# Nine expert weight sets split once during the second attention, kept on the chip, and used by blocks of 128 rows

### What is the reference?

```python
def _L1_ffn_ref(x, gate_w, base_wgu, base_wd, exp_wgu, exp_wd):
    xt = x.reshape(-1, H)                        # 2048 x 256
    base_y = _swiglu_mlp(xt, base_wgu, base_wd, I)   # I = 704: silu(x@wg) * (x@wu) @ wd
    logits = xt @ gate_w                         # 8 experts
    probs = jax.nn.softmax(logits.astype(jnp.float32), axis=-1)
    topw, topi = jax.lax.top_k(probs, TOP_K)     # TOP_K = 2
    topw = topw / jnp.sum(topw, axis=-1, keepdims=True)
    cw = jnp.zeros((T, E), x.dtype).at[jnp.arange(T)[:, None], topi].add(topw)
    out = base_y
    for e in range(E):
        ye = _swiglu_mlp(xt, exp_wgu[e], exp_wd[e], I)
        out = out + cw[:, e:e + 1] * ye
    return out.reshape(orig_shape)
```

### What was edited?

During the second attention, 16 pieces of 2448 columns are loaded in float32, split by ScalarE (high) and GpSimd (low) at the end of each tile's step, and stored as bf16 halves to DRAM: together all nine weight sets. The last stage loads the halves once, about 2.2 MB for each set, into one buffer that keeps all nine. Blocks and base units have 128 rows in place of 256: 39 blocks and 16 base units, 12 of them ahead of the blocks. TensorE finds a block's weights by a register that holds the expert's column. A unit's up still takes 66 matmuls, of 128 columns now in place of 256; its down takes 17 for its 128 rows, in place of 18, since the last 64 rows of the hidden layer are stacked, high over low, into one full chunk. ScalarE's and VectorE's operations take two chunks at once. To make room, the routing's tables lie where experts 6 and 7 go, and the blocks' buffers lie in the part of `xT` that the first 12 base units have used; so the first slots are fetched, and the last weight set behind them, when those units' up is done.

```diff
...
-SB = 256
+SB = 128
...
+WORDS1 = W1 + (HF1 + 1) * D
+CW = (E1 + 1) * WORDS1 // NT
...
+        self.split = nc.dram_tensor("expert_words", (2, P, (E1 + 1) * WORDS1), BF16).ap()
...
-    UP, DOWN = W1, W1 + HF1 * D
-    WORDS = W1 + HF1 * D + D
+    WORDS, SPAN = WORDS1, 2 * WORDS1
 
     def __init__(self, nc, ctx, K):
...
+        self.split = K.split
+        self.b = ctx.enter_context(nc.sbuf_tensor("w1_b", [P, (E1 + 1) * self.SPAN], BF16))
+        self.base_loaded, self.loaded = K.sem("w1_base_loaded"), K.sem("w1_loaded")
+
+    def load(self, eng, e, sem):
+        dst = self.b[:, e * self.SPAN:(e + 1) * self.SPAN].rearrange("p (h n) -> p h n", h=2)
+        eng.dma_start(dst, self.split[:, :, e * self.WORDS:(e + 1) * self.WORDS].rearrange("h p n -> p h n")).then_inc(sem, 16)
+
+    def columns(self, i):
+
+        return [((half * HF1 + c) * P) for half in range(2) for c in (2 * i, 2 * i + 1)] if i < 2 else [4 * P, 2 * HF1 * P, (HF1 + 4) * P]
...
+            def fetch(a):
+                wait(sp, low_ready, a.t - 1)
+                sp.dma_start(whole[:, a.b, :], ins["f1_words"][:, ds(a.t * CW, CW)]).then_inc(whole_loaded[a.b], 16)
+
+            def store(a):
+                sp.wait_ge(low_ready, a.t + 1)
+                for hl in range(2):
+                    sp.dma_start(K.split[hl, :, ds(a.t * CW, CW)], halves[:, a.b, hl, :]).then_inc(halves_stored[a.b], 16)
+
+            def step(a):
+                store(a)
+                fetch(a.at(2))
+            fetch(tile(0))
+            fetch(tile(1))
+            over(sp, 0, NT - 2, step)
+            store(tile(NT - 2))
+            store(tile(NT - 1))
+            for b in range(2):
+                sp.wait_ge(halves_stored[b], 32 * (NT // 2))
...
+                low_half(a)
+
+            def low_half(a):
+                pool.wait_ge(high_ready, a.t + 1)
+                pool.tensor_tensor(out=halves[:, a.b, 1, :], in0=whole[:, a.b, :], in1=halves[:, a.b, 0, :], op=ALU.subtract).then_inc(low_ready, 1)
...
+                if now:
+                    high_half(p)
+
+            def high_half(a):
+                act.wait_ge(whole_loaded[a.b], a.turn * 16 + 16)
+                wait(act, halves_stored[a.b], a.turn * 32)
+                act.activation(halves[:, a.b, 0, :], whole[:, a.b, :], ACT.Copy).then_inc(high_ready, 1)
...
-    HU = 6
+    HU = 12
...
+        xr_rows = xT[:, 0, 0, 0:4 * RW].rearrange("p (b n) -> p b n", b=2)
+        xr = xT[:, 0, 0, 0:4 * RW].bitcast(F32).rearrange("p (b n) -> p b n", b=2)
+        xg = xT[:, 0, 1, 0:4 * D].rearrange("p (b h c m) -> p b h c m", b=2, h=2, c=DC)
+        y = xT[:, 1, 0, 0:4 * D].bitcast(F32).rearrange("p (b d) -> p b d", b=2)
...
+        ps_u = [[ps(f"u{b}{i}") for i in range(NU)] for b in range(2)]
+        ps_d, ps_m = ps("d"), ps("m")
+        ps_t = ps_m[:, :].bitcast(BF16)
...
-            weights.load(sp, E1, 0)
+            weights.load(sp, E1, weights.base_loaded)
+            for e in range(E1 - 2):
+                weights.load(sp, e, weights.loaded)
             sp.wait_ge(S["expert_ready"], 1)
+            weights.load(sp, E1 - 2, weights.loaded)
+            sp.wait_ge(S["sent"], 16 * 2 * NT)
+            sp.wait_ge(S["up_ps"], HU * NU)
 
             def fetch(n):
                 b = n.t - HU
-                expert = sp.value_load(plan.expert[0:1, ds(b, 1)], min_val=0, max_val=E1 - 1)
-                use = b + 1
-                wait(sp, weights.low_down, use - 1)
-                wait(sp, weights.high_down, use - 1)
-                weights.load(sp, expert, 1 - n.b)
-                if isinstance(n.t, int) and n.t == HU:
-                    sp.wait_ge(S["sent"], 16 * 2 * NT)
                 wait(sp, S["t_ps"], b - 1)
                 wait(sp, S["dest_ready"], b - 1)
-                sp.dma_start(xr[:, n.b, :, :], slots[ds(b * SB, SB), :].rearrange("(p a) m -> p a m", a=TU)).then_inc(xr_loaded[n.b], 16)
-            blocks(sp, fetch)
+                sp.dma_start(xr[:, n.b, :], slots[ds(b * SB, SB), :]).then_inc(xr_loaded[n.b], 16)
+            fetch(tile(HU))
+            fetch(tile(HU + 1))
+            weights.load(sp, E1 - 1, weights.loaded)
+            blocks(sp, fetch, HU + 2)
...
-            over(pool, 0, NT // 2, low)
-            weights.take_low_up(pool, 0, 0, 2, 1)
-            over(pool, NT // 2, NT, low)
-            weights.take_low_down(pool, 0, 0, 2)
+            over(pool, 0, NT, low)
...
+                pool.indirect_dma_start(out=outs[:, :], out_offset=bass.IndirectOffsetOnAxis(ap=dest[:, n.k % 4:n.k % 4 + 1], axis=0),
+                                        in_=y[:, n.b, :], in_offset=None).then_inc(sent_out[n.b], 16)
+            blocks(pool, send, per=4)
...
-            def up(n, x, slot):
-                for c in range(NH):
-                    q, bank = n.t * NH + c, (n.k * NH + c) % 4
-                    wait(pe, S["hf_ready"], q - 3)
-                    for half in range(2 if c < HF1 else 1):
-                        col = (half * HF1 + c) * P if c < HF1 else 2 * HF1 * P
+            def expert(n):
+
+                pe.reg_load(place[n.b], plan.expert[0:1, ds(n.t - HU, 1)])
+
+            def expert_at(n):
+                return pe.snap(place[n.b], min_val=0, max_val=(E1 - 1) * weights.SPAN)
+
+            def up(n, x, at):
+
+                wait(pe, S["hf_ready"], (n.t - 1) * NU)
+                K.hold(pe)
+                for i in range(NU):
+                    for j, col in enumerate(weights.columns(i)):
                         parts = [(wh, xh, kc) for wh, xh in ((0, 0), (1, 0), (0, 1)) for kc in range(DC)]
-                        for i, (wh, xh, kc) in enumerate(parts):
-                            w0 = kc * 2 * HID1 + col
-                            last = pe.matmul(ps_u[bank][:, half * SB:(half + 1) * SB], wb[:, slot, wh, w0:w0 + P], x(xh, kc),
-                                             start=(i == 0), stop=(i == len(parts) - 1))
+                        for m, (wh, xh, kc) in enumerate(parts):
+                            last = pe.matmul(ps_u[n.b][i][:, j * SB:(j + 1) * SB],
+                                             words[:, ds(at + (wh * weights.WORDS + kc * 2 * HID1 + col), P)], x(xh, kc),
+                                             start=(m == 0), stop=(m == len(parts) - 1))
                     last.then_inc(S["up_ps"], 1)
 
-            def down(n, slot):
+            def down(n, at):
                 pe.wait_ge(S["hb_high"], n.t + 1)
                 pe.wait_ge(S["hb_low"], n.t + 1)
-                wait(pe, S["y_ready"], n.t - 1)
-                for a in range(TU):
-                    parts = [(hh, wh, c) for hh, wh in ((0, 0), (1, 0), (0, 1)) for c in range(NH)]
-                    for i, (hh, wh, c) in enumerate(parts):
-                        w, w0 = (P, W1 + c * D) if c < HF1 else (HT1, DOWN)
-                        last = pe.matmul(ps_d[n.b][:, a * D:(a + 1) * D], hb[0:w, n.b, hh, c, a * P:(a + 1) * P],
-                                         wb[0:w, slot, wh, w0:w0 + D], start=(i == 0), stop=(i == len(parts) - 1))
+                wait(pe, S["y_ready"], n.t)
+                parts = [(hh, wh, c) for hh, wh in ((0, 0), (1, 0), (0, 1)) for c in range(HF1)] + [(0, 0, HF1), (0, 1, HF1)]
+                for m, (hh, wh, c) in enumerate(parts):
+                    last = pe.matmul(ps_d[:, 0:D], hb[:, n.b, hh, c, :], words[:, ds(at + (wh * weights.WORDS + W1 + c * D), D)],
+                                     start=(m == 0), stop=(m == len(parts) - 1))
                 last.then_inc(S["down_ps"], 1)
...
             def up_block(n):
-                b = n.t - HU
-                pe.wait_ge(weights.low_up, b + 2)
-                pe.wait_ge(S["xg_ready"], b + 1)
-                up(n, lambda hl, kc: xg[:, n.b, hl, kc, :], n.b)
+                pe.wait_ge(S["xg_ready"], n.t - HU + 1)
+                up(n, lambda hl, kc: xg[:, n.b, hl, kc, :], expert_at(n))
+
+            def down_block(n):
+                down(n, expert_at(n))
...
             transposes(tile(HU))
+            down_base(tile(HU - 1))
+            pe.wait_ge(weights.loaded, 16 * E1)
+            expert(tile(HU))
             up_block(tile(HU))
             transposes(tile(HU + 1))
-            down(tile(HU - 1), 2)
 
             def step(n):
 
+                expert(n)
                 up_block(n)
                 transposes(n.at(1))
-                down_block(n.at(-1), 1 - n.b)
+                down_block(n.at(-1))
...
-            over(act, 0, NT // 2, gate)
-            for kc in range(DC):
-                weights.take_high_up(act, 0, 2, 1, kc)
-            over(act, NT // 2, NT, gate)
-            weights.take_high_down(act, 0, 2)
+            over(act, 0, NT, gate)
...
+            def silus(n):
+                for i in range(NU):
+                    q = n.t * NU + i
+                    act.wait_ge(S["up_ps"], q + 1)
+                    wait(act, S["hf_ready"], q - NU + 1)
```

(179 more changed lines are left out.)

108 lines of the change are left out of this document (30 added, 78 removed).

### What does the profiler show before the change?

The page is one execution under the profiler, slowest core; times in us unless marked ns, Lnnn a source line. Parts: engine busy times, 40 slices in busy tenths (PEclk is TensorE's granted clock), DMA queues, the critical chain, the costliest instruction groups (busy, mean ns, idle before and its releaser), DMA issues. The chain is left out here.

```text
span 1690.2 us, 28938 instructions
## 1 busy us (share of the span) xinstructions
PE 1460.3 (86%) x9639; PEld 1163.9 (69%) x9639; DVE 1131.1 (67%) x2363; ACT 746.4 (44%) x1351; POOL 765.8 (45%) x424
## 2 busy tenths in 40 slices
PE   3998898979998887765889888888768999999997
PEld 2887777879997554442667666676756677777775
DVE  7999992766664369885877877777536354444445
ACT  3666665511111236562434334343243366666661
POOL 0000000233331039983545354544242769999980
PEclk9999999989997798977999999999958999999999
DMA  4233330000000212437000000000011355565534
GB/s 202 105 145 149 131 130 0 0 1 1 0 0 18 86 42 100 139 84 146 1 1 1 0 0 0 0 0 1 0 52 40 137 217 196 208 225 205 194 137 162
DMA packets 53475, 137.59 MB, mean 81 GB/s; under 512 B 13568, under 2 KB 38496, under 8 KB 47264
## 3 DMA queue, kind: packets, MB, share of 16 engines
q1 hardware_dynamic: 49664, 126.45, 21.7%
q0 software_dynamic: 3744, 10.29, 1.7%
HBM read 118.15 MB, written 18.58 MB: 81 GB/s over the span
## 5 line engine op out<-in xcount | busy, mean ns | idle before, releaser
L2143 PE MATMUL g_u<-g_xg,w_b 128*128 128x256 bf16 x1518 | 172.5, 275 | 1.2 <-POOL w_b L1233 1.2
L1639 POOL TENSOR_TENSOR b_fold<-b_feat 128x1024 f32<-128x1024 f32 x32 | 75.1, 2347 | 215.0 <-ACT b_feat L1679 215.0
L2143 PEld LDWEIGHTS g_u<-g_xg,w_b 128*128 128x128 bf16 x1518 | 147.9, 99 | 22.2 <-POOL w_b L1233 1.4
L2155 PE MATMUL g_d<-w_b,g_hb 128*128 128x256 bf16 x1116 | 162.5, 275 | 0.0
L447 PE MATMUL ps_mean<-x,diag 128*128 128x256 f32 x512 | 119.7, 394 | 45.7 <-ACT diag L406 45.7
L2319 DVE TENSOR_TENSOR g_hf<-g_silu,g_u 128x256 f32<-128x256 f32 x186 | 75.8, 420 | 119.3 <-ACT g_silu L2260 119.0
L1753 PE MATMUL b_ps_f<-wb,b_xb 128*128 128x512 bf16 x576 | 140.2, 391 | 12.6 <-POOL b_xb L1651 10.3
L447 PEld LDWEIGHTS ps_mean<-x,diag 128*128 128x128 f32 x512 | 99.8, 197 | 64.9 <-ACT diag L406 45.9
L2155 PEld LDWEIGHTS g_d<-w_b,g_hb 128*128 128x128 bf16 x1116 | 94.5, 97 | 64.4 <-issue 39.1
L1395 POOL TENSOR_TENSOR h<-h,e_rnd 128x512 f32<-128x512 f32 x64 | 133.3, 2118 | 8.2 <-ACT e_rnd L1451 8.0
L1233 POOL TENSOR_TENSOR w_b<-w_f,w_b 128x2816 bf16<-128x2816 f32 x24 | 132.7, 5528 | 5.5 <-ACT w_b L1218 5.5
(11 more groups left out here) (258 smaller groups left out, 3368.6 us busy)
## 6 DMA issues: line engine op xcount, KB each, us to landing
w_f<-in_f_up SPq DMA_DIRECT2D x24, 1408.0 KB
x<-in_x SPq DMA_DIRECT2D x16, 2048.0 KB, 7.7
w_f<-in_f_down SPq DMA_DIRECT2D x24, 640.0 KB
e_grow<-gates SPq DMA_DIRECT2D x8, 1024.0 KB, 4.7
g_xr<-slots SPq DMA_DIRECT2D x23, 260.0 KB, 6.9
slots<-zero SPq DMA_DIRECT2D x1, 5888.0 KB, 23.1
w_f<-expert_outputs SPq DMA_DIRECT2D x8, 512.0 KB, 8.2
e_wu_f<-in_f_up SPq DMA_DIRECT2D x8, 352.0 KB, 5.3
```

Source lines behind the costliest of these rows:

```text
L1639: pool.tensor_tensor(out=fold[:, j, :, :], in0=f[:, :, 0:half], in1=f[:, :, half:F1], op=ALU.add).then_inc(S["folded"], 1)
L2143: last = pe.matmul(ps_u[bank][:, half * SB:(half + 1) * SB], wb[:, slot, wh, w0:w0 + P], x(xh, kc), start=(i == 0), stop=(i == len(parts) ...
L2155: last = pe.matmul(ps_d[n.b][:, a * D:(a + 1) * D], hb[0:w, n.b, hh, c, a * P:(a + 1) * P], wb[0:w, slot, wh, w0:w0 + D], start=(i == 0), ...
```

### How fast was the old version?

| what | value |
|---|---|
| time, median of 3 runs | 1688.79 us (1688.7 to 1692.04) |
| the profiled execution's own time | 1691.95 us |
| its span in the trace | 1690.2 us |
| mean granted TensorE clock | 0.943 |
| busy share: PE, PEld, DVE, ACT, POOL | 86%, 69%, 67%, 44%, 45% |
| last stage, 1239 to 1690 us: TensorE busy | 423 of 451 us |
| of it 1352 to 1663 us, the 23 blocks and what surrounds them | 310.8 of 311 us, clock 0.99, 189 GB/s from DMA |

### What was expected?

TensorE was taken to bound the last stage, so the pace of 128-column matmuls counted. Units -46 us, gate -6, last weight set +8 and second attention +8 gave -36 us: 1653 us, between 1615 and 1720.

### Did it help?

New time over old: 1.067, so slower.

The changed kernel takes 1804.34 us (median of 4 runs) against 1690.01 us for the kernel before in the same comparison: a ratio of 1.067, with a 95% interval of 1.065 to 1.069. It is slower by 114 us; 36 us faster was forecast. The profiled execution's span is 1803.5 us, against 1690.2 before.

The account below looks back on a forecast made before the run.

Parts of the forecast that it names:

- the sum: Whole kernel: -46 us in the units, -6 in the gate, +8 for the last weight set, +8 in the second attention: -36 us.
- Second attention: Low half fits GpSimd's 9.37 us idle time; its start on VectorE's last pass costs half a us per tile, 8 us.
- Pace of 128 columns: Last stage: matmuls in long series with register addresses take 62 ns, 4.1 us for 66; 75 ns or more: one in four.
- The strongest way to be slower: Last stage: weight loads no longer hide behind shorter matmuls, or register arithmetic paces them alike; stage about 85 us longer, near 1774.
- Its second form: Last stage: register arithmetic paces the matmuls as unhidden weight loads would, 6.5 us for 66 and 8.4 us a unit.
- the row of the loads: Profile row giving weight loads 99 ns each; used to price 66 of them at 6.5 us.
- The down without its 64-row loads: Last stage: 64-row loads cost 1.26 us of a 5.08 us down; without them 128 rows cost 1.9 us.
- The saving forecast for the units: Last stage: 348 us after against 394 before, 46 us less, chiefly from 7,040 rows instead of 7,936 and the downs.
- The wait for the last weight set: Ahead of the first block: TensorE waits for 2.2 MB, some 11 us, instead of for a split; 8 us more in all.
- The 1720 us estimated from that figure: Whole kernel: at the skill's 81 ns per 128-column matmul, units would take 415 us and the kernel about 1720 us.

### Why was the prediction wrong?

The main cause of the 114 us is two terms of the sum that were priced far too low. GpSimd's new operation, the subtraction that makes the low bf16 halves of the weights, was put ahead of a pass of VectorE that TensorE waits for, which made the second attention 84 us longer. And addresses formed from a register set TensorE's pace in the blocks, which took 336.8 us where the 23 larger ones took 297.7 and 252 were forecast (39 x 6.45). Starting the low half later, with nothing else changed, brought the kernel from 1804.3 to 1732.9 us; a constant weight address in the blocks alone, which leaves out the choice of the expert, to 1694.1; both together to 1616.8, 4.4% below the kernel before. Of the 150 us between forecast and result, 76 lie in the second attention and 83 in the blocks; the rest of the sum came out 9 us better than forecast.

(An up is the first series of 66 matmuls of a unit of rows, a down the 17 behind it; a block is a unit of 128 rows with one expert.)

1. **Second attention: forecast 8 us more, measured 84.** The step that failed: the low half fits into GpSimd's idle time, and its start on VectorE's last pass costs half a us a tile. It did fit, and the collision was seen, but not its size: the two operations don't share the time. VectorE's float32 pass over 128x2048 numbers started 0.07 us after GpSimd's 4.81 us operation and took 5.82 us in place of 1.23, as if it ran when the other was done. TensorE waited about 6.1 us for it in each tile, where it had waited 1.4, and its granted clock fell to a mean of 0.89 of the full 2.4 GHz in that stretch, from 1.00. A tile took 31.84 us in place of 27.05. Starting the low half 1.66 us later, behind that pass, gave back 71 us and the clock of 1.00. The kernel before had the sign: GpSimd's multiplication took 3.63 us alone and 4.60 us where VectorE's 1.35 us pass had started 0.22 us before it. The order of the starts sets which engine waits, and here it was the one that TensorE depends on. The Trainium skill, SBUF — State Buffer, section Who interferes with whom, states an exclusive lock, held for the whole instruction, on a port pair that VectorE and GpSimd share, for the VectorE instructions that use that pair; this trace's 5.82 us agrees. The prediction had not used it.

2. **Pace of 128 columns: forecast 62 ns a matmul, measured 56 in base units and 89 in blocks.** The step that failed: one pace of 62 ns in long series, with register addresses as without. The transposes' 56 ns did carry over to long series with constant addresses: 66 matmuls, each with its own load of weights, in 3.69 us. With register addresses, where 66 matmuls use 44 different ones, an up took 5.86 us. Forming them cost about 133 ns each in a series of their own beside the matmuls: with 33 of the 44 left an up took 4.4 to 4.6 us, with 22 or none 3.69 us. Before, the weights' addresses were constants and the expert came in by the DMA's address. A block of 128 rows took 8.71 us in place of the 6.45 forecast (6.0 for the unit, 0.45 for the transposes); with a constant address it took 5.77 us.

3. **The strongest way to be slower** was named as weight loads that no longer hide, or register arithmetic with the same effect, at 6.5 us an up and 1774 us. Its second form came true at 5.86 us an up. The first did not, since the base units load the same kind of weights at 56 ns. So the cause of the blocks' loss was named, but as a side remark and priced by the row of the loads: 99 ns for each of 66, where the runs show about 133 ns for every different address. That its block of 8.85 us (with the transposes) lies near the 8.71 measured is luck. The second attention was not among the named ways at all.

4. **What was right, and what by luck.** The down without its 64-row loads takes 1.86 us for 128 rows in base units (1.9 forecast). The saving forecast for the units existed: with both causes taken away the kernel was 74 us faster than the one before and 36 us below the forecast, since a base unit took 5.54 us (6.0 forecast) and a block 5.77 (6.45 forecast). The wait for the last weight set, forecast at 11 us, looks right and isn't: 10.5 us do pass from the last base up to the first block's, but TensorE waited for the set for only 1.48 us of them, and with a constant address 9.0 us passed without any wait for it. TensorE's waits ahead of the first block came to 5.1 us, where they had been 3.1: 2 us more, not 8.

5. **The Trainium skill's figure.** The Trainium skill, TensorE: Matmul & The Clock Gate, section Back-to-back issue gap, gives about 81 ns for 128 columns in a stream of loads and matmuls. This trace shows 56 ns over series of 66 at full clock, so the measurement decides here. The 1720 us estimated from that figure came nearer than the forecast, but for another reason.

### What carries over to other kernels?

Idle time of GpSimd is not always free room: where a VectorE pass like this one (float32, a tile and a constant) starts in the same microsecond, place the new operation behind it if the critical engine waits for the pass (here 1.66 us later was worth 71 us). An operation that shows two durations in the profile before, as GpSimd's 3.63 and 4.60 us, is a sign to look for. Before data kept on the chip are addressed by a register, count the different addresses for each series of matmuls and compare their time with the matmuls' own; halving the columns (111 to 56 ns here) halves the time that hides them. A change whose sum speaks for it can lose by two placements that have little to do with its idea.

### What did the runs show of the hardware that was not expected?

- An address formed from a register costs TensorE about 133 ns in a long series of matmuls, but nothing in these runs while the matmuls beside it last longer: with 0 and with 22 addresses 66 matmuls took 3.69 us, with 33 4.4 to 4.6 us, with 44 5.83 to 5.89 us. With 22, it made no difference whether they were the high or the low halves'. The shorter downs were slower than this price explains.
- Matmuls of 128 columns, each with a fresh load of 128 columns of weights, ran at 56 ns each over 66 in a row, though one load takes 98 ns in the records: 66 of them would be 6.5 us one after the other, and all were done in 3.69, so their records overlap each other as well as the matmuls.
- This VectorE pass (a tile of 128x2048 float32 and a constant) and GpSimd's operations on two tiles don't slow each other by shares: the one that starts second waits for the first. A pass of 1.23 us became 5.82 us beside an operation of 4.81 us, and with the order reversed the 3.63 us operation became 4.60 us beside a pass of 1.35 us. VectorE's reductions kept their 1.22 us beside the same low half.
